# A root of the small constant as ScalarE's first operation

## The diff under test

ScalarE first takes the root of `eps` into the one-column tile `spare`, behind the wait for `eps`. The root of block 0 keeps its wait for the variances alone. The dummy exponential, which also writes `spare`, gets a wait for that first root.

```diff
+            def load_root():
+
+                act.wait_ge(S["eps_ready"], 1)
+                a.activation(spare[:], eps[:], ACT.Sqrt).then_inc(S["spare_done"], 1)
+
             def root(b):
                 at = slice(2 * BLOCKS[b][0], 2 * BLOCKS[b][-1] + 2)
-                if b == 0:
-                    act.wait_ge(S["eps_ready"], 1)
                 act.wait_ge(S["aggr_ready"], 2 * BLOCKS[b][-1] + 2)
                 a.activation(std[:, at], mv[:, at, 1], ACT.Sqrt, bias=eps[:]).then_inc(S["std_ready"], 1)
 
             def load_exp():
 
                 act.wait_ge(S["std_ready"], len(BLOCKS))
+                act.wait_ge(S["spare_done"], 1)
                 a.activation(spare[:], std[:, 0:1], ACT.Exp).then_inc(S["spare_done"], 1)
...
+            load_root()
             root(0)
             plain_x(0)
```

## What the kernel has to compute

```python
xn = (x - mean(x)) / sqrt(var(x) + 1e-5)          # x: 1024 tokens x 256
q, k, v = rope(xn @ Wq), rope(xn @ Wk), xn @ Wv   # 16 heads of 16
beta = clip(sigmoid(xn @ Wg + bg), 0.8, 0.9995)
# S = S * beta + phi(k) v^T over the tokens; y = phi(q) S / (phi(q) . z)
attn = y @ Wo + bo
mlp = (silu(xn @ gate_w) * (xn @ up_w)) @ down_w
experts = sum of 8 routed rows of up_embed, weighted by silu(xn . down_embed) and a softmax
out = x + attn + mlp + experts
```

## The kernel as it stood

| what | before |
|---|---|
| device time, median of 3 runs (lowest to highest) | 182.09 us (182.06 to 182.10) |
| the profiled execution's own time / its span | 182.63 / 180.6 us |
| TensorE busy | 165.8 us, 92% of the span |
| VectorE / ScalarE / GpSimd busy | 121.2 / 69.1 / 71.8 us |
| GpSimd writes `eps` | at 0.73 us, 0.10 us long |
| SyncE issues the input blocks | the first at 0.74 us, the other three from 1.65 to 3.04 us |
| ScalarE's only earlier instruction, a DMA issue | at 0.73 us, 0.40 us long |
| TensorE's first operation | at 7.70 us |

### Its profile

One profiled execution on the slowest core, in us unless ns is written; L12 is line 12 of the kernel. 1 busy time (PEld: TensorE's weight loads), 2 busy tenths in 40 slices (PEclk: granted clock), 3 DMA queues, 4 the chain that ended last, 5 costly groups with the idle time before them and its releaser, 6 DMA issues.

```text
span 180.6 us, 4832 instructions
## 1 busy us (share of the span) xinstructions
PE 165.8 (92%) x1934; PEld 134.0 (74%) x1934; DVE 121.2 (67%) x321; ACT 69.1 (38%) x146; POOL 71.8 (40%) x89
## 2 busy tenths in 40 slices
PE   0299699999989999999999999999999999999993
PEld 0145588888767777788987778888778889888982
DVE  0399996999999999989546667946379242233210
ACT  0456997915944529400093331149312400400000
POOL 6011940049707656169620590094246068000000
PEclk9999999999999999999999999999999999999999
DMA  5999800000002103040012000000110010000101
GB/s 177 271 408 420 325 0 7 0 0 25 4 0 40 54 5 89 4 87 4 0 33 58 4 4 2 0 29 4 53 38 4 0 62 0 0 4 0 62 0 58
DMA packets 4786, 10.54 MB, mean 58 GB/s; under 512 B 567, under 2 KB 1870, under 8 KB 4638
## 3 DMA queue, kind: packets, MB, share of 16 engines
q1 hardware_dynamic: 4478, 9.86, 15.8%
q0 software_dynamic: 144, 0.33, 1.2%
q10 hardware_dynamic: 144, 0.07, 0.2%
HBM read 9.19 MB, written 1.06 MB: 57 GB/s over the span
## 4 chain that ended last, share of the span: by engine, by line
PE 78%; DVE 12%; ACT 4%; issue 2%; DMA 2%; ACTq 0%; DVEq 0%
PE bank L701 33%; PE bank L882 16%; PE bank L896 8%; PE bank L893 4%; PE bank L864 3%; PE bank L821 3%; PE bank L856 2%; PE bank L873 2%; PE bank L800 2%; DMA work<-x 2%; PE bank L839 2%; DVE deT L343 2%; PE bank L790 2%; DVE stats L946 1%; DVE xnT L969 1%
## 5 line engine op out<-in xcount | busy, mean ns | idle before, releaser
L882 PE MATMUL bank<-down,mid 128*128 128x256 f32 x128 | 29.0, 382 | 0.0
L882 PEld LDWEIGHTS bank<-down,mid 128*128 128x128 f32 x128 | 24.7, 196 | 2.5
L701 PE MATMUL bank<-xnT,gate_p 128*128 128x512 f32 x96 | 25.1, 399 | 0.6 <-DVE mid L1098 0.6
L701 PE MATMUL bank<-xnT,up_p 128*128 128x512 f32 x96 | 25.4, 403 | 0.1
L701 PEld LDWEIGHTS bank<-xnT,gate_p 128*128 128x128 f32 x96 | 17.6, 188 | 4.5 <-issue 1.0
L701 PEld LDWEIGHTS bank<-xnT,up_p 128*128 128x128 f32 x96 | 17.4, 188 | 4.1 <-issue 0.6
L422 POOL TENSOR_TENSOR qz<-phi,zt 128x256 f32<-128x256 f32 x8 | 7.3, 906 | 30.5 <-DVE zt L1109 30.5
L408 POOL TENSOR_TENSOR ropeA<-ropeA,phi 128x256 f32<-128x256 f32 x16 | 13.3, 849 | 11.6 <-DVE phi L981 11.6
L597 ACT ACTIVATE sil<-bank 128x512 f32<-128x512 f32 x16 | 9.6, 598 | 21.4 <-PE bank L701 21.2
L701 PE MATMUL bank<-early_p,xnT 128*128 128x272 f32 (+1 forms) x84 | 16.5, 342 | 0.4 <-DVE xnT L969 0.4
L896 PE MATMUL bank<-ue,coef 128*128 128x256 f32 x64 | 15.1, 379 | 0.0
(11 more groups left out here) (144 smaller groups left out, 310.1 us busy)
## 6 DMA issues: line engine op xcount, KB each, us to landing
work<-x SPq DMA_DIRECT2D x4, 256.0 KB, 5.5
prob<-w_gu SPq DMA_DIRECT2D x2, 512.0 KB, 10.0
mid<-w_gu SPq DMA_DIRECT2D x2, 512.0 KB, 11.1
down<-w_down SPq DMA_DIRECT2D x1, 1024.0 KB, 13.5
phi<-x SPq DMA_DIRECT2D x4, 256.0 KB, 3.5
out<-phi SPq DMA_DIRECT2D x4, 256.0 KB, 2.9
carry<-carried SPq DMA_DIRECT2D x7, 128.0 KB, 2.9
early<-w_vr SPq DMA_DIRECT2D x1, 528.0 KB, 8.0
```

The lines of the kernel that those rows point to most:

```text
L701: mm = t_.matmul(out_, lhs(a), rhs(b), start=i == 0, stop=i == n - 1)
L882: mm = t_.matmul(place("down", g)[:, 0:HID], mid[:, m, group_cols(g, HT)], down[:, m, :], start=m == 0, stop=m == MC - 1)
```

## Expected

One dependent chain of small operations was taken to bound the kernel where the change acts. 182.09 - 1.28 = 180.81 us, taken as 180.9 us for a late block; 8 times in 10 between 180.55 and 181.6 us.

## Timing with the edit

New time over old: 0.9923, so faster.

The changed kernel takes 180.87 us (median of 17 runs, 180.20 to 181.98) against 182.41 us for the kernel before, timed beside it (17 runs, 181.84 to 182.68). The ratio is 0.9923, 95% interval 0.9909 to 0.9936. Times 182.41 us, that is a gain of 1.40 us, between 1.17 and 1.66 us. (The two medians alone differ by 1.54 us, inside that interval.)

The account below looks back on a forecast made before the run.

Parts of the forecast that it names:

- The load hangs on that constant alone: On ScalarE: with a root of the constant first, the table load waits only for that constant, ending near 2.7 us.
- Removed from the path: 1.28 us: Between VectorE's first variances and ScalarE's root: the table load leaves the path, 1.28 us less.
- a late input block or the second weight block: At the front: work waiting for transfers could absorb gain; input blocks land about 7 to 8.5 us, the weight block at 8.0.
- this slack: At the consumers of the second weight block: about a microsecond left after it lands.
- An earlier start shows at the end: After 26 us: TensorE is busy almost without a gap, so an earlier start reaches the end time.
- Shifted VectorE operations meet GpSimd's differently: On VectorE beside GpSimd: strongest way to a slower kernel, one more loss giving 182.5 us; chance of slower 0.03.
- The loss of 1.7 us: On VectorE: one more loss from meeting GpSimd's operations, 1.7 us, giving 182.5 us.
- the 2.92 us subtraction: On VectorE: took 2.92 us against 1.22 us for its equal at 29.31 us, hinting at losses from meeting GpSimd.
- 0.1 us for a late block: At the input blocks: a little lost to a late block, taking the sum of 180.81 us to 180.9 us.

## Looking back

### Why the prediction was right

The main cause is one table load of 1.28 us that left the path. In the kernel before it stood between VectorE's first variances and the root that the whole normalisation hangs on; in the changed kernel it runs at 1.16 us, while the input is still in flight. From the first statistics to the root it took 2.35 us before and 1.01 us after, 1.34 us less, and the kernel became 1.40 us faster (1.17 to 1.66 us).

- "The load hangs on that constant alone." Right in effect, and the load was freer still: it started at 1.16 us, right behind ScalarE's DMA issue, and its row does not name the constant's write as its releaser. Which wait the load gets decided the case. With only the two wait lines of the first root swapped, so that the load had the wait for the constant, the time was 0.9919 of that before, with no operation added. With an early operation kept but the load put back behind the variances it was 0.9998. With the early root and two waits on the first root it was 0.9941 (0.9910 to 0.9972). So neither the operation nor the root's single wait is the gain; both are means to move the load.
- "Removed from the path: 1.28 us." Right: the path lost the load's 1.28 us and some hundredths at its ends. A second load put behind the variances, with its operation, made the root 1.52 us later than before and the kernel 1.06 us longer (0.73 to 1.39 us); 0.42 us of the difference came back on VectorE, whose subtraction of 128x1024 elements then ran clear of GpSimd's conversion of the second weight block (1.23 in place of 1.65 us). The Trainium skill, page "ScalarE: Activation LUTs", section "What ACT_TABLE_LOAD costs", gives about 1.28 us for the load, as here, and about 1.38 us of drain, 2.66 us for a switch. No run here shows that drain where the load was moved or doubled: the first load of the doubled pair went straight into its operation, from 4.62 to 5.91 us. By 2.66 us the estimate would have been 179.75 us (182.41 - 2.66), against 180.87 us measured.
- That a late input block or the second weight block could absorb some of the gain: not so. The second block's statistics began at 7.54 us, right behind the operation in front of them. GpSimd's conversion of the second weight block ended at 11.84 us, and VectorE's subtraction that needs it began at 13.18 us, 1.34 us later; the forecast had put this slack at about a microsecond.
- "An earlier start shows at the end." Right: from VectorE's subtraction into `deT` near 20 us to the end, the four profiles in which TensorE's granted clock did not fall take 159.56 to 159.65 us, whatever the front did.
- "Shifted VectorE operations meet GpSimd's differently." True, but to the other side and small. Before, a subtraction of 1.23 us took 1.65 us beside GpSimd's conversion; after, it ran ahead of the conversion, and the normalisation behind it took 0.70 us in place of 0.40 us. That is 0.12 us for the better in these two profiles, and with the 1.34 us at the root it makes the 1.46 us by which the front became shorter. Over the seven kernels that were profiled this meeting cost between nothing and 0.64 us. The loss of 1.7 us that the forecast named as the way to a slower kernel did not come: the 2.92 us subtraction took 2.91 us.

The forecast of 180.9 us was met within 0.03 us, partly by chance: it started from 182.09 us, where the kernel before took 182.41 us beside the changed one, and it held back 0.1 us for a late block, which was not needed. The term of the sum, 1.28 us, lies inside the measured interval. A case in between fits too: with the load held until the first statistics the gain was 0.90 us (0.49 to 1.32), where the root's earlier start gives 0.43 us and a shorter meeting with GpSimd's conversion (0.20 in place of 0.42 us) another 0.22 us; the rest is within the interval.

### What to carry to other kernels

A load that ran while the first input was in flight cost nothing here; behind the data, at the head of a dependent chain, it went into the end time almost in full. When a gain of this size is checked in single profiles, take out first what shifts beside it: here the landing of the input, the meeting of VectorE with GpSimd and TensorE's clock. The exponential's load at 13.61 us is still on the changed kernel's chain of waits; moving it was not tried.

### What was not expected of the hardware

TensorE's granted clock fell to 0.50, the lower of its two levels (1.2 and 2.4 GHz), from 19 to 22 us in the changed kernel's profiled execution. TensorE had been idle between 15.96 and 17.15 us and again for 0.78 us before 18.59 us. The kernel before had the same idle times (1.19 and 0.78 us) and the kernel with swapped waits nearly the same (1.15 and 0.78 us), and both kept 1.00, so the gaps alone don't settle it; what does stays open. Of the changed kernel's 17 runs six had a mean clock of 0.989 to 0.991 and a median of 181.49 us, the other eleven one of 180.75 us: 0.74 us. It does not come with the change: of the kernel before, 16 of 29 runs had such a clock in one batch and 4 of 18 in another.

VectorE and GpSimd delayed each other by who came first. In the kernel before, the conversion began first and the subtraction was stretched; these are its rows of VectorE and GpSimd:

```profile
11.43 1.65 DVE L334 TENSOR_TENSOR early_p<-early,early_p 128x1024 fp32r<-128x1024 f32 x1 [0.41 <-ACT early_p L542]
```

```profile
11.15 0.85 POOL L401 CAST early_p<-early 128x800 fp32r<-128x800 f32 x1 [7.55 <-DMA early<-w_vr]
```

With the load held until the first statistics the subtraction began first and kept its 1.23 us, and the conversion was stretched to 1.31 us:

```profile
10.63 1.23 DVE L334 TENSOR_TENSOR early_p<-early,early_p 128x1024 fp32r<-128x1024 f32 x1 [0.41 <-ACT early_p L547]
```

```profile
11.25 1.31 POOL L401 CAST early_p<-early 128x800 fp32r<-128x800 f32 x1 [7.66 <-DMA early<-w_vr]
```

The Trainium skill, page "SBUF — State Buffer", section "Who interferes with whom", says that issue order decides who blocks on the port pair that the two engines share; these rows agree.

The first input block's landing moved between 3.56 and 4.50 us over seven profiles with the same issue at 0.74 us, which is two thirds of the effect that was measured here; two profiles alone can't tell such a difference from the change.
